# A recommendation tower on one core: eleven tables looked up on TensorE instead of ten, a denser product layout, and gathers that wait for TensorE's progress

### Which function is being tuned?

```
e = jnp.stack([tbl_0[ids[:, 0]], ..., tbl_26[ids[:, 26]]], axis=1)      # 512 x 27 x 128
interactions = jnp.einsum('bnd,bmd->bnm', e, e)
z = interactions[:, i, j]                                               # i < j: 351 pairs
h = jnp.concatenate([z, dense_ctx], axis=1)                             # 512 x 367
h = jnp.maximum(h @ W_top1 + b_top1, 0.0)                               # 512 wide
h = jnp.maximum(h @ W_top2 + b_top2, 0.0)                               # 256 wide
y = h @ W_top3
```

### Which lines change?

It picks 11 tables (the added one has 1250 rows), so 16 are gathered, in four full quads a tile and 64 gathers. Eight groups (tiles 0 and 1) are transposed behind picks 2, 3, 4 and 6 to 10 (`DUE`), and all four units of a tile now stand together in `steps`. VectorE makes its chunks of `hot` in two instructions a table, with both operands tensors: the ids, and the row numbers, which ScalarE has put into PSUM (`psN`); ScalarE makes the last two chunks of every table (`BY_ACT`).

`ET` is laid out feature by batch row without padding, so a product has 104 stationary and 108 moving columns in place of 122 and 104; the copies of zeros into the padding are gone ("no scratch writes"). Each unit has two copies in place of four, VectorE's of the first bank and ScalarE's of the second. `gram` is written in four DMAs of 32 partitions a tile (`write_blocks`), the reading waits for all four, and there are five reads a tile (`read_pairs`). For the last tile GpSimd issues chunks 3 and 1, SP chunks 0 and 2.

GpSimd waits at the head of gather group n (2 to 12) until n-1 picks are done, and at groups 13 to 15 until 4, 6 and 8 units are done. The ring has 10 buffers.

```diff
-    BY_ACT = [1 if CH[k] == min(CH) or k % 2 else 2 for k in range(FP)]
+    BY_ACT = [2] * FP
+    HOT_SPLIT = 3
+    PICKED_BEFORE = {2: 1, 3: 2, 4: 3, 5: 4, 6: 5, 7: 6, 8: 7, 9: 8, 10: 9, 11: 10, 12: 11}
+    MULTIPLIED_BEFORE = {13: 8, 14: 12, 15: 16}
-    RING = 8
-    LAG = 1
-    DURING_PICKS = FP - LAG
+    RING = 10
+    DUE = [2, 3, 4, 6, 7, 8, 9, 10]
+    DURING_PICKS = len(DUE)
-        ET = sb("ET", [P, T, G, S, Q])
-        gram = sb("gram", [P, 2, J, G])
+        ET = sb("ET", [P, T, G, F, S])
+        gram = sb("gram", [P, 2, S, F, G])
+        psN = psH[:, 1, 0, 0:2 * CM].rearrange("p (x c) -> p x c", x=2)
+        def write_blocks(eng, t, s):
+            src = gram[s:P:S, t % 2, s, :, :].rearrange("i (b j) g -> i b (j g)", b=NB)
+            eng.dma_start(blocks[t, :, s, :, :].rearrange("b i x -> i b x"), src).then_inc(blocks_out[t], 16)
+        def read_pairs(eng, t, c):
+            r = 0
+            for b, first, end in CHUNKS[c]:
+                n = WIDTH * (end - first)
+                src = blocks[t, b, :, first:end, :].rearrange("s i (j g) -> (i j) s g", g=G)
+                eng.dma_start(zT[r:r + n, t, c, :].rearrange("r (s g) -> r s g", s=S), src).then_inc(chunk_in[t][c], 16)
+                r += n
...
+                for x in range(S):
+                    write_blocks(sp, t, x)
+                sp.wait_ge(blocks_out[t], 16 * S)
+                for c in range(NC) if t < T - 1 else (0, 2):
+                    read_pairs(sp, t, c)
...
+                if n in PICKED_BEFORE:
+                    pool.wait_ge(picked, PICKED_BEFORE[n])
+                if n in MULTIPLIED_BEFORE:
+                    pool.wait_ge(multiplied, MULTIPLIED_BEFORE[n])
...
+            pool.wait_ge(blocks_out[T - 1], 16 * S)
+            read_pairs(pool, T - 1, 3)
+            read_pairs(pool, T - 1, 1)
...
-                for c in range(CH[k] - BY_ACT[k]):
-                    dve.tensor_scalar(hot[:, k % 2, c, :], pick_ids[:, k % TABLES, :], row_number(k, c), None, ALU.is_equal
-                                      ).then_inc(hot_ready, 1)
+                own = CH[k] - BY_ACT[k]
+                for first, end in ((0, HOT_SPLIT), (HOT_SPLIT, own)):
+                    shape = [V, end - first, B]
+                    numbers = psN[:, int(CH[k] != min(CH)), first:end]
+                    dve.tensor_tensor(hot[:, k % 2, first:end, :], pick_ids[:, k % TABLES, :].unsqueeze(1).to_broadcast(shape),
+                                      numbers.unsqueeze(2).to_broadcast(shape), ALU.is_equal).then_inc(hot_ready, 1)
...
-PICKED = 10
-TAIL = 4
+PICKED = 11
+WIDTH = 9
+CHUNKS = [[(2, 0, 14)], [(1, 0, 14)], [(0, 0, 8), (1, 14, 17)], [(2, 14, 26)]]
```

More of the change, by code:

```diff
@@ L38, in dlrm_tower @@
     J = F - 1
-    W = (J - TAIL) // 2
     DN = dense_rows.shape[0]
-    BLOCK_ROWS = [W * W, W * W, W * W, J * TAIL]
-    ROWS = BLOCK_ROWS[:3] + [BLOCK_ROWS[3] + DN]
-    NC = len(ROWS)
+    NB = F // WIDTH
+    NC = len(CHUNKS)
+    PAIR_ROWS = [sum(WIDTH * (end - first) for b, first, end in chunk) for chunk in CHUNKS]
+    ROWS = PAIR_ROWS[:NC - 1] + [PAIR_ROWS[NC - 1] + DN]
     N1 = w2.shape[0] // P
@@ L190, in quads @@
             return [("quad", n) for n in range(a, b)]
[L192 to L197, removed]
         def mlp(t):
             return [("layer1", t), ("layer2", t), ("layer2_end", t)]
[L202 to L207, removed]
+        steps = units(0) + quads(8, 9) + units(1) + quads(9, 11) + mlp(0) + quads(11, 12) + units(2)
+        steps += quads(12, 13) + [("layer3", 0)] + quads(13, 14) + mlp(1) + quads(14, 16) + [("layer3", 1)] + units(3)
+        steps += mlp(2) + [("chunk", 0), ("layer3", T - 2), ("chunk", 1), ("chunk", 2),
+("chunk", 3), ("relu1", T - 1), ("layer2", T - 1), ("layer3", T - 1)]
         block = ctx.enter_context(nc.Block())
@@ L390, in _ @@
                 pick(x)
-                if x >= LAG:
-                    transposes(x - LAG)
-            pe.wait_ge(pad_zero, T)
+                for n in range(DURING_PICKS):
+                    if DUE[n] == x:
+                        transposes(n)
             for step, x in steps:
@@ L579, in chunk_rows @@
     n = len(features)
-    w = (n - 1 - TAIL) // 2
     def pair(i, j):
@@ L584, in pair @@
         return a * n - a * (a + 1) // 2 + b - a - 1 if i < j else -1
-    chunks = [[pair(i, j) for i in range(w) for j in range(1, w + 1)],
-              [pair(i, j) for i in range(w) for j in range(w + 1, 2 * w + 1)],
-              [pair(i, j) for i in range(w, 2 * w) for j in range(w + 1, 2 * w + 1)],
-              [pair(i, j) for i in range(n - 1) for j in range(n - TAIL, n)]]
-    chunks[3] += [n * (n - 1) // 2 + x for x in range(n_dense)]
+    chunks = [[pair(i, j) for b, first, end in chunk for i in range(first, end)
+               for j in range(WIDTH * b, WIDTH * (b + 1))] for chunk in CHUNKS]
+    chunks[-1] += [n * (n - 1) // 2 + x for x in range(n_dense)]
     return [c + [-1] * (128 - len(c)) for c in chunks]
-PICKED = 10
-TAIL = 4
+PICKED = 11
+WIDTH = 9
+CHUNKS = [[(2, 0, 14)], [(1, 0, 14)], [(0, 0, 8), (1, 14, 17)], [(2, 14, 26)]]
 def kernel(**inputs):
```

121 lines of the change are left out of this document (44 added, 77 removed).

### What did one profiled run look like?

One profiled execution on the slowest core, in us unless ns is written; L12 is line 12 of the kernel. 1 busy time (PEld: TensorE's weight loads), 2 busy tenths in 40 slices (PEclk: granted clock), 3 DMA queues, 4 the chain that ended last, 5 costly groups with the idle time before them and its releaser, 6 DMA issues.

```text
span 132.0 us, 1993 instructions
## 1 busy us (share of the span) xinstructions
PE 112.8 (85%) x728; PEld 98.6 (75%) x728; DVE 70.2 (53%) x145; ACT 66.9 (51%) x109; POOL 79.7 (60%) x76
## 2 busy tenths in 40 slices
PE   5889990099969996799979697599999999999993
PEld 5757670088758884688779696599997997999891
DVE  4399999205998999740016636141166313671131
ACT  4099993065989989444146544331166012671021
POOL 2288998878777898787877777777778500000000
PEclk9999999559999999689999999869999999999999
DMA  1997688713847699111212274116512540005300
GB/s 50 331 367 246 217 209 249 248 51 80 266 112 272 175 391 294 51 51 53 60 40 60 63 199 104 57 42 203 112 46 65 174 87 0 5 0 156 51 0 1
DMA packets 15779, 17.28 MB, mean 131 GB/s; under 512 B 9881, under 2 KB 11993, under 8 KB 15642
## 3 DMA queue, kind: packets, MB, share of 16 engines
q1 hardware_dynamic: 13450, 12.44, 30.9%
q0 software_dynamic: 2176, 4.46, 11.9%
q10 hardware_dynamic: 144, 0.26, 0.7%
HBM read 15.45 MB, written 1.71 MB: 130 GB/s over the span
## 4 chain that ended last, share of the span: by engine, by line
POOL 46%; PE 33%; issue 12%; DMA 5%; DVE 1%; ACT 1%; DVEq 0%
POOL rows L276 46%; PE psG L326 13%; PE psH L340 8%; PE psH L370 6%; DMA ids_sb<-in_ids 4%; PE psG L352 3%; DMA rows<-in_tbl,ids_sb 2%; PE psT L289 2%; PE psH L383 1%; ACT ET L485 0%; DVE y_sb L459 0%; DVE gram L437 0%; DVE gram L438 0%; ACT h L540 0%; DVEq L436 0%
## 5 line engine op out<-in xcount | busy, mean ns | idle before, releaser
L276 POOL DMA_INDIRECT rows<-in_tbl,ids_sb x68 | 78.8, 1159 | 24.4 <-issue 20.4
L309 PE MATMUL psG<-hot,parts 128*128 128x512 f32 x176 | 45.8, 417 | 1.0 <-ACT parts L498 1.0
L309 PEld LDWEIGHTS psG<-hot,parts 128*128 128x128 f32 x176 | 34.5, 201 | 9.4 <-ACT parts L498 1.3
L422 DVE TENSOR_SCALAR hot<-pick_ids,row_no 128x512 fp32r<-128x512 int32 x76 | 31.1, 479 | 4.7 <-DMA pick_ids<-in_picked_ids 2.7
L326 PE MATMUL psG<-ET 128*122 128x104 f32 x256 | 29.7, 277 | 0.8 <-ACT ET L489 0.8
L326 PEld LDWEIGHTS psG<-ET 128*122 128x122 f32 x256 | 29.0, 194 | 1.2 <-issue 1.2
L437 DVE COPY gram<-psG 26x208 f32<-26x208 f32 (+1 forms) x17 | 8.3, 486 | 27.8 <-PE psG L326 27.8
L289 PE MATMUL psT<-ident,rows 128*128 128x128 f32 x68 | 11.6, 294 | 13.3 <-DMA rows<-in_tbl,ids_sb 12.0
L289 PEld LDWEIGHTS psT<-ident,rows 128*128 128x128 f32 x68 | 8.2, 148 | 16.6 <-DMA rows<-in_tbl,ids_sb 14.0
L427 DVE TENSOR_TENSOR parts<-table,parts 128x1024 fp32r<-128x1024 f32 (+1 forms) x10 | 13.3, 1326 | 7.3 <-ACT parts L501 7.2
L529 ACT COPY gram<-psG 26x208 f32<-26x208 f32 (+1 forms) x17 | 8.3, 490 | 16.2 <-PE psG L326 16.2
(11 more groups left out here) (27 smaller groups left out, 46.1 us busy)
## 6 DMA issues: line engine op xcount, KB each, us to landing
table<-in_tbl SPq DMA_DIRECT2D x6, 512.0 KB, 5.2
table<-in_tbl SPq DMA_DIRECT2D x4, 640.0 KB, 5.9
pick_ids<-in_picked_ids SPq DMA_DIRECT2D x9, 256.0 KB, 4.5
pair_blocks<-gram SPq DMA_DIRECT2D x8, 176.0 KB, 2.1
rows<-in_tbl,ids_sb POOLq DMA_INDIRECT x68, 2.8
w_sb<-in_w SPq DMA_DIRECT2D x1, 1024.0 KB, 9.0
zT<-pair_blocks SPq DMA_DIRECT2D x12, 60.5 KB
w_sb<-in_w SPq DMA_DIRECT2D x1, 512.0 KB, 9.5
```

The source lines that it names most:

```text
L276: pool.indirect_dma_start(out=rows[:, n % RING, x, :], out_offset=None, in_=gathered_tables[f], in_offset=bass.IndirectOffsetOnAxis(ap=ids ...
L309: last = pe.matmul(psP[:, k % 2, :], parts[:, k % 2, x, c, :], hot[:, k % 2, c, :], start=x == 0 and c == 0, stop=x == 1 and c == CH[k] - 1)
L422: dve.tensor_scalar(hot[:, k % 2, c, :], pick_ids[:, k % TABLES, :], row_number(k, c), None, ALU.is_equal).then_inc(hot_ready, 1)
```

### What were the times without the change?

| | |
|---|---|
| three runs | 131.71, 133.88, 137.08 us; median 133.88 us |
| the profiled execution | 133.85 us, of it 132.0 us span (first to last instruction) |
| busy share of the span | PE 85%, PEld 75%, POOL 60%, DVE 53%, ACT 51% |
| mean granted TensorE clock | 0.948 |
| GpSimd gathers | 68, 78.8 us busy |

### What happened to the run time?

Faster: a run takes 3.2% less time than it did.

The changed kernel takes **128.75 us** (median of ten runs, 126.95 to 129.18), the kernel before beside it 134.42 us (ten runs, 131.71 to 139.11). The ratio is 0.968, with a 95% interval of 0.959 to 0.976: faster by 3.2%. Medians and ranges in this document are of all executions and ratios of the fast ones alone, since some executions of every kernel here take some per cent longer, the kernel before more often; so the two medians differ by more than the ratio says. Forecast were 127.4 us, 123.5 to 133.0. The profiled execution took 128.85 us, 127.3 of it span, at a mean granted clock of 0.973.

The account below looks back on a forecast made before the run. Gathering on GpSimd was taken as well over half the chain, TensorE a third. First unit at 64.9 plus 41.7 gives 106.6; with 14.5 + 0.4 + 2.7 + 1.3 a span of 125.5, plus 1.85: 127.4 us, range 123.5 to 133.0.

Parts of the forecast that it names:

- The compare: VectorE's picks: 1.02 ns an element, 3.33 us for an 8-chunk table, 4.38 for a 10-chunk one; first unit at 64.9.
- An eleventh table costs nothing: In the picks: TensorE needs 4.2 us for a short pick, 5.1 for a long one, and hides in VectorE's time.
- The gathers and their waits: GpSimd: 1.25 us a gather with issue, every group lands before it is wanted, and the new waits cost nothing.
- The products: TensorE's units: the larger of the stationary and moving operands' times, 93 ns a product, 5.95 us a tile, -3.5 us.
- From the first unit to the last: TensorE from 64.9 us on: 39.6 us of work, 41.7 with waits, so the last unit ends at 106.6.
- three issues of 0.43 us: Tile 0's round trip: issue price of the writes, which with a landing of 1.8 to 2.1 end at 75.0.
- Behind the last unit: The tail: 14.5 us as before, plus waits of 0.4 at chunk 0, 2.7 at chunk 1 and 1.3 of clock.
- the 2.7 us: The tail: wait for chunk 1, with GpSimd's two plain reads taken at 3.4 us for both.
- the 1.3 of clock: The tail: added for a fall of the granted clock after the wait for chunk 1.
- rival 1: The tail: GpSimd's two reads are cheap, 1.9 us both, without a fall of clock; 124.5 us, chance 0.14.
- the bound from the gather: The tail: lower price of GpSimd's two plain reads, 0.94 us each for any size.
- Rivals 3, 4 and 5: Compare slower than `split_low` (154 at 1.7 ns; 0.05); gathers stay at 2.06 us (141; 0.05); products at 111 ns (131.9; 0.06).

Follow-up runs that it names:

- picked_12: The changed kernel with a twelfth table (1250 rows) picked and 60 gathers left: 134.36 us, ratio to the kernel before 1.016.
- before_compare: The kernel before with only the new compare (two instructions a table, row numbers in PSUM): 126.51 us, the kernel before beside it 133.88.
- compare_scalar: The changed kernel with the old compare put back, one instruction a chunk with the row number as a scalar: 128.88 us.
- no_pacing: The changed kernel without GpSimd's waits for picks and units at the head of the gather groups: 129.89 us, ratio to the kernel before 0.968.
- both halved kernels: The changed kernel with products taking only half the stationary columns (129.09 us), or only half the moving ones (128.90 us), one run each.
- units2_first: The changed kernel with tile 2's units and the transposes ahead of them moved in front of tile 0's first two layers: 125.66 us.

### Why was the prediction right, and where it was wrong?

**The compare: right.** Forecast 3.33 and 4.38 us a table, measured 3.33 and 4.40; with `split_low` 4.47 and 5.80 a pick. The first unit came at 64.5, forecast 64.9. The copy of a pick took 585 ns (forecast near 607), a unit's copy 0.91 us (0.9). The prediction quotes the Trainium skill (VectorE: DVE Perf Modes, "The perf-mode tier table") for the new form being the slower one for VectorE. The trace agrees: 0.55 us a chunk against 0.40.

**"An eleventh table costs nothing": wrong as a reading, though not in the sum.** It was true of TensorE alone. The sum held VectorE's 5.8 us for it; `picked_12` shows that such a table is paid in full where VectorE sets the pace. That the first unit came earlier nonetheless goes with the waits for gathers that are gone from the picks, and `before_compare` gets there with ten tables 0.9 us sooner. No run took the changed kernel back to ten, so how that 0.9 us divides between the table and the rest is open.

**What shortens the picks: undersold.** The prediction took the gathers' speed as a condition that would be met and gave the credit to VectorE's sum. It said that the effect of the compare on GpSimd did not change the sum, since later places covered the gathers anyway. For the changed kernel's time that holds (`compare_scalar`), though the 5.1 us of waits there show that the places alone don't cover the slow gathers. But `before_compare` removes all 12.0 us of waits for gathers without new places, table or layout, and 7.3 us of span with them. I had not asked what one part does alone.

**The gathers and their waits: right at the end, not in each length.** No idle time of TensorE ends at a gather, the waits of GpSimd cost nothing (`no_pacing`), and the last gather started at 93.2. But the gathers are not at 0.94 us in all the picks, and with issue they take 1.49 us in the short picks and 1.45 in the long ones where 1.25 were forecast (three to 4.47 us, four to 5.80). Once a pick one takes about 1.66, or 1.75 in the long ones: the one at 13.22 starts inside `split_low` (from 12.85), the one at 42.59 as well (from 42.04), and those at 11.97 and 15.19, during a compare, take 0.94. `split_low` reads two operands in SBUF, the compare one. This is the case that the Trainium skill (SBUF — State Buffer, "Who interferes with whom") describes for a VectorE instruction with two SBUF inputs and a GpSimd instruction that reads SBUF; the trace agrees, with 0.7 to 0.8 us lost, and the prediction, which cited the section, had used only its other half. The rows say how long the hold is: the gather ends 0.90 us after `split_low` does, at 14.88 where `split_low` ends at 13.98, and at 44.33 where it ends at 43.44. One that starts just behind the instruction's start loses more: 2.27 us at 45.98 in `before_compare`.

**The products: right.** 93 ns forecast, (6.14 - 0.257)/63 = 93.4 measured, and the rule of the larger operand stands by both halved kernels. It took 3.5 us off TensorE, all of it given back in the next step.

**From the first unit to the last: wrong by 4.6 us.** Forecast 41.7, measured 46.3. The step that failed is the round trip of tile 0, and in it first "three issues of 0.43 us", taken from writes of 128 partitions. A write of 32 partitions in three blocks takes longer. The writes by line, issue in ns:

```profile
L156 SPq DMA_DIRECT2D pair_blocks<-gram x16: 582/603/1092, 71.7 to 113.8; - x16
```

For tile 0 four took 3.10 us. The chain that ended last, in order of time, has the landing of the fourth write and that of the fifth read (start us, length us):

```profile
74.18 2.41 DMA pair_blocks<-gram
...
78.43 2.15 DMA zT<-pair_blocks
```

The fourth write was issued 2.49 us after the first and not 1.3 (+1.2), and landed after 2.41 and not 1.9 (+0.5), so that the reads began 4.92 us after the first write where 3.2 were forecast. The reads were issued as forecast, but layer 1 began 4.3 us behind the first of them where 3.7 were forecast (+0.6): their landing was taken too short. The rest, 0.1, is that TensorE came to layer 1 a little early; layer 1 waited 3.04 us and not 0.6 (+2.4). The clock then fell, which I had expected in the tail and not here: 5.38 us for 3.75 (+1.6). The other waits came out 0.5 us smaller (0.72 for 0.85, 0.19 for 0.3, none for the third layer's copy), and TensorE's own work 1.1 us larger, at most 0.2 at each change of one kind of work to another. `units2_first` shows that the exposed round trip is the cause: with it hidden the wait is gone and 3.1 us of the time with it.

**Behind the last unit: wrong by 2.4 us the other way.** Forecast 14.5 + 4.4, measured 16.5. Chunk 0 waited 1.41 us where 0.4 were forecast, 0.6 of the difference by the same price of a write (1.92 us for three issues and not 1.3). But chunk 1 did not wait at all: GpSimd's two plain reads took 1.73 us together, for 936 runs, and not 3.4, and so neither the 2.7 us nor the 1.3 of clock came. Even at 1.73 us the prediction's own sum leaves a wait of 1.0, and rival 1 kept one of 1.1. It was hidden because chunk 1 was wanted later: 8.7 us behind the last unit's end and not 7.3, as chunk 0 and its work came late. The stage's other 0.5 us are spread over its steps. The price is that of rival 1, and this term of the sum was mis-sized; the bound from the gather, 0.94 us whatever the size, was the right one to be near. Rivals 3, 4 and 5 did not come.

Together: 0.4 us early, 4.6 late, 2.4 early give the 127.3 us of span, forecast 125.5. Two misses cancelled in part: the 4.6 us without the 2.4 would have made 131.6 us of time. A round trip priced from rows of its own shape would have made the order of `steps` the thing to question.

### What carries over to other kernels?

A change of many parts can win by one of them and lose by the rest: put the part that acts on the bound alone into the kernel before, as here, where the new form of the compare took 7.3 us off the profiled span and the whole change 4.7. Price a DMA's issue from a row of its own shape (partitions and blocks), and follow every round trip through memory to who waits for it, also those in the middle of the kernel that were hidden before the work around them got shorter. Where a round trip is exposed, other work can be moved in front of its consumer, or the trip made shorter: the first gave 3.1 us at tile 0, the second took 0.9 off the wait at the last tile. No run tried either at the other's place. Where gathered groups are due one behind each pick, compare the length of a group of gathers with that of a pick: a faster pick can uncover the gathers again.

### What did the runs show of the hardware that was not expected?

- A gather that starts while VectorE runs `split_low`, a two-tensor instruction with both inputs in SBUF, ends 0.90 us after that instruction does: 1.61 to 1.76 us in the changed kernel and up to 2.28 in `before_compare`, in place of 0.94. During the two-tensor compare with one input in PSUM it takes 0.94.
- Issuing a write of 32 partitions in three blocks took 0.60 us on SP (0.58 to 1.09), 0.66 and 0.81 on ScalarE's queue, against 0.39 (0.33 to 0.44) for 128 partitions in the kernel before.
- The two plain DMAs issued by GpSimd, of 432 and 504 runs of 128 bytes, took 0.85 and 0.88 us, about what a gather of 128 rows takes.
- A wait of TensorE of about 3 us was followed by a fall of the granted clock in seven profiled executions and by none in two, at the same place of almost the same kernel; it costs 1.6 us.
